# GpSimd's long pieces of work cut into small ones, and VectorE's tile table in three parts

## The chip, the cores and the metric

One core of one Trainium2 chip runs the program once per launch. The metric is the device time of a launch in microseconds (us).

## What is computed

x has 32 sequences of 128 tokens with 128 features, ctx_768 has 96 features per token. Two blocks follow each other, both on a normalised x and added to it:

```python
def _L0_xattn_ref(hidden_states, encoder_hidden_states, Wq, Wk, Wv, Wo, bo):
    ...
    scores = jnp.einsum('bhsd,bhkd->bhsk', q, k) * scale
    probs = jax.nn.softmax(scores, axis=-1)
    out = jnp.einsum('bhsk,bhkd->bhsd', probs, v)
    ...
    out = out @ Wo + bo
    return out
...
def moe_ff(x, gate_w, w1, w2, w3):
    ...
    topk_scores, topk_idx = jax.lax.top_k(scores, TOPK)
    topk_probs = jax.nn.softmax(topk_scores, axis=-1)
    ...
    h = jax.nn.silu(jnp.einsum('td,edh->eth', xf, w1)) * jnp.einsum('td,edh->eth', xf, w2)
    out_e = jnp.einsum('eth,ehd->etd', h, w3)
    out = jnp.einsum('etd,te->td', out_e, weight)
    ...
h = layernorm(x, ln1_scale, ln1_shift)
x = x + attention(h, wq, wk, wv, wo, bo)
h = layernorm(x, ln2_scale, ln2_shift)
x = x + moe_ff(h, gate_w, w1, w2, w3)
```

The first attention (A) looks from x at the context, with 16 heads of 64. The second (B) is causal inside a sequence, with 16 heads of 8. Then each token goes to 2 of 8 experts of 256 hidden features.

## The kernel before

A group is 4 sequences, so 512 tokens; there are 8 groups. The program is a pipeline over iterations it = -1 to 8, each with 16 steps s, each step with 6 gaps k. In iteration it, attention A of group it runs (one step is 4 heads of one sequence), while attention B and the routing of group it-1 are put into the gaps, and the rows of group it-2 are written to lists in memory. Iterations 2 to 6 are a loop; the others are written out. In iteration 8 no attention A is left; the experts' tiles begin there ("beats") and go on after it to the end. Each engine has its own queue, written out by hand: what stands in which gap is told by the constants at the top, and an engine works its queue strictly in order. Semaphores join the engines.

One step of attention A: TensorE makes scores (L643 to L645), VectorE their maximum (nmax_a, L1177), ScalarE the exponential (p_a, L1002), VectorE the sum (den_a, L1188) and its reciprocal (rden_a, L1192), GpSimd multiplies (p_a, L1556, `normalise_a`), TensorE transposes the result (L689) and multiplies it with the values (L729). Attention B works the same way, without GpSimd: maximum nmax_b (L1310), exponential p_b (L1075), transposes (L830), copy pt_b (L1317), product (L843), and at the end of a sequence the division (rden_b and o_b, L1323 and L1325).

Beside that, GpSimd has four long pieces. `split_moe` (L1534) cuts the weights w1 and w2 of all experts into a high and a low part, w12_hi and w12_lo, and then clears k_diag, which takes the place of the loaded weights; `list_consts` (L1559) makes constants for routing. Both stand in iteration 0 ahead of step 4. `make_rows` and `scatter_rows` write rows of tokens to the experts' lists. `pad_lists` (L1615) writes 128 padding rows behind the list of each expert, with eight indirect DMAs, in iteration 7 behind the last scatter (step 8, gap 5).

VectorE makes the routing (`start_m` L1328 and `probs_m` L1353, at step 15) and, once the lists of the first six groups are known, a table of expert tiles (`tile_table`, L1380: 13 operations on at most 128x440 elements, each waiting for the one before) in iteration 7 at step 7, gap 0. SyncE loads the first tile of the experts (`load_tile`, L547) when the table, the lists, the padding and the last scores of attention A are done; TensorE starts iteration 1 when the split weights and the cleared k_diag are there (L958).

Of the kernel before, what the change touches and what calls it, by code (L numbers as in the profile page):

```python
# [26 lines left out]
P = 128  # L27
NB = 4
# [37 lines left out]
TABLE_GAP = (7, 0)  # L66
# [3 lines left out]
HMT_GAP, GATE_GAP, RANK_GAP, EE_GAP, PROBS_GAP = (14, 5), (15, 0), (15, 4), (15, 3), (15, 4)  # L70
# [44 lines left out]
def build(nc, n_groups, x, ctx, Wq, Wk, Wv, Wo, bo_a, ln1_s, ln1_b, wq, wk, wv, wo, bo_b,  # L115
# [72 lines left out]
    with es:  # L188
# [971 lines left out]
        def _(dve):  # L1160
# [167 lines left out]
            def start_m(it, s, k):  # L1328
                if (s, k) == GATE_GAP:
# [23 lines left out]
            def probs_m(it, s, k):  # L1353
                if (s, k) == PROBS_GAP:
# [5 lines left out]
                    if (n_due := due(it - 1, 16 * 2 * NB, 0)) is not None:  # L1360
# [3 lines left out]
                                             op1=ALU.mult).then_inc(route, 1)  # L1364
                    dve.wait_ge(rank_done, it)
# [14 lines left out]
            def tile_table(p):  # L1380

                n, cap, j0 = PARTS[p][1], caps[p], p * PARTS[0][1]
# [17 lines left out]
                dve.tensor_reduce(cum[:], cum8[:], AX, ALU.add).then_inc(tab, 1)  # L1400
                dve.wait_ge(tab, p * TAB + 5)
# [3 lines left out]
                dve.tensor_reduce(e_f[:, 0:n], past[:, 0:n, :], AX, ALU.add).then_inc(tab, 1)  # L1405
                dve.wait_ge(tab, p * TAB + 7)
# [84 lines left out]
            tile_table(1)  # L1491
# [13 lines left out]
        def _(pool):  # L1505
# [28 lines left out]
            def split_moe():  # L1534

                pool.wait_ge(w_moe_in, 32)
                w_in = [moe_in[:, i, :].rearrange("d (e h) -> d e h", e=EXPERTS) for i in range(2)]
                cols = [slice(2 * P * i, 2 * P * i + 2 * P) for i in range(2)]
                for i in range(2):
                    pool.tensor_copy(w12_hi[:, :, cols[i]], w_in[i]).then_inc(moew_done, 1)  # L1540
                for i in range(2):
                    pool.wait_ge(moew_done, i + 1)
                    pool.tensor_tensor(w12_lo[:, :, cols[i]], w_in[i], f32(w12_hi[:, :, cols[i]]), ALU.subtract).then_inc(moew_done, 1)
                pool.wait_ge(moew_done, 4)
                pool.memset(f32(k_diag[:]), 0.0).then_inc(moew_done, 1)
# [69 lines left out]
            def pad_lists():  # L1615
# [5 lines left out]
                pool.wait_ge(padat_done, 2)  # L1621
                for e in range(EXPERTS):
                    pool.indirect_dma_start(lists[:, :], bass.IndirectOffsetOnAxis(ap=pad_at[:, e:e + 1], axis=0),
                                            pad_row[:], None, bounds_check=rows - 1, oob_is_err=False).then_inc(pads_in, 16)
# [116 lines left out]
```

## Time and profile before

| | us |
|---|---|
| median of 3 runs | 1138.15 |
| lowest and highest run | 1137.52, 1139.67 |
| profiled execution | 1137.67 |
| its span, first to last instruction | 1135.6 |
| TensorE busy in the span | 943.8 |
| VectorE busy | 782.9 |
| ScalarE busy | 665.1 |
| GpSimd busy | 480.2 |
| mean granted clock of TensorE, share of full | 0.94 |

Busy time is a mean over stages with different limits, so it does not tell what a change in one stage is worth. In the profile PE is TensorE, PEld its weight loads, DVE VectorE, ACT ScalarE, POOL GpSimd and SP SyncE. A name such as p_a<-p_a,rden_a says what is written from what; L1556 is a line of the kernel. "[15.48 <-POOL p_a L1556]" behind a row says that the engine was idle for 15.48 us before this instruction, and what released it. x2 means two instructions that follow each other, shown as one.

### The profile page before, as it was taken

What the parts mean: (1) busy time and instruction counts of PE and PEld (TensorE: products, weight loads), DVE (VectorE), ACT (ScalarE), POOL (GpSimd) and SP (SyncE); (2) the same over time, 40 slices, a digit from 0 to 9 for tenths busy, and PEclk for the clock granted to TensorE, in tenths of its full rate; (3) what the DMA queues carried; (4) which work ended last, traced back from release to release, by engine and by line L of the source; (5) the groups of instructions that cost most, each with busy time, mean ns of one, the idle gap of its engine ahead of it and who ended that gap; (6) DMA issues with size and microseconds to landing.
All of it is one profiled execution on the core that took longest, in us unless ns stands there. A gap on an engine that the chain in (4) does not pass through costs nothing. (4 is left out here: it accounts for less than half of the span.)

```text
span 1135.6 us, 22531 instructions
## 1 busy us (share of the span) xinstructions
PE 943.8 (83%) x6412; PEld 774.0 (68%) x6412; DVE 782.9 (69%) x2032; ACT 665.1 (59%) x2033; POOL 480.2 (42%) x687
## 2 busy tenths in 40 slices
PE   4747789978997998799879977997889877998684
PEld 3535568857875787578667866885677756886563
DVE  2426768886887788778777886788674665676563
ACT  2426667657665775577557646764664446665463
POOL 2272521255227322741364246324542255434774
PEclk8769999999999999999999999999986879999897
DMA  7000010071000100010002000100010032212173
GB/s 217 10 1 8 1 28 20 18 176 46 22 18 9 42 14 16 9 44 12 16 9 51 5 16 18 48 0 10 24 34 19 18 108 73 69 46 58 57 202 95
DMA packets 78949, 47.99 MB, mean 42 GB/s; under 512 B 11834, under 2 KB 75837, under 8 KB 78880
## 3 DMA queue, kind: packets, MB, share of 16 engines
q1 hardware_dynamic: 74080, 38.08, 13.3%
q0 software_dynamic: 4800, 9.08, 2.5%
q8 instruction: 32, 0.52, 0.2%
q14 instruction: 37, 0.30, 0.1%
HBM read 20.48 MB, written 19.17 MB: 35 GB/s over the span
## 5 line engine op out<-in xcount | busy, mean ns | idle before, releaser
L1556 POOL TENSOR_TENSOR p_a<-p_a,rden_a 128x512 f32<-128x512 f32 x128 | 133.2, 1041 | 318.0 <-DVE rden_a L1192 317.9
L1002 ACT ACTIVATE p_a<-ps_sa,nmax_a 128x128 f32<-128x128 f32 x512 | 146.2, 370 | 159.5 <-DVE nmax_a L1177 159.4
L1075 ACT ACTIVATE p_b<-ps_sb,nmax_b 128x128 f32<-128x128 f32 x372 | 107.2, 382 | 47.6 <-DVE nmax_b L1310 43.9
L1188 DVE TENSOR_REDUCE den_a<-p_a 128x4 f32<-128x512 f32 x128 | 86.9, 679 | 65.4 <-ACT p_a L1002 65.4
L843 PEld LDWEIGHTS ps_ob<-v_b,pt_b 128*128 128x128 f32 x1024 | 127.9, 196 | 0.0
L843 PE MATMUL ps_ob<-v_b,pt_b 128*128 128x9 f32 x1024 | 125.6, 250 | 0.0
L1317 DVE COPY pt_b<-ps_tb 128x512 f32<-128x512 f32 x128 | 88.4, 691 | 53.8 <-PE ps_ob L843 53.2
L729 PE MATMUL ps_oa<-pt_a,v_a 128*64 128x128 f32 x1024 | 87.7, 294 | 33.2 <-ACT pt_a L1014 33.2
L1014 ACT ACTIVATE pt_a<-ps_ta 128x512 f32<-128x512 f32 x128 | 78.2, 611 | 57.0 <-PE ps_ta L689 57.0
L1638 POOL DMA_INDIRECT picked<-ys,xt x78 | 78.8, 1011 | 76.6 <-ACT ys L1115 58.0
L1177 DVE TENSOR_REDUCE nmax_a<-ps_sa 128x4 f32<-128x512 f32 x128 | 87.8, 686 | 28.3 <-PE ps_sa L645 27.8
L689 PE MATMUL ps_ta<-ident,p_a 128*128 128x128 f32 x512 | 81.9, 285 | 20.6 <-POOL p_a L1556 20.5
L764 PE MATMUL ps_x<-wo_sb,ot_a 128*128 128x128 f32 x512 | 90.9, 303 | 8.7 <-ACT v_a L1026 5.6
L1183 DVE TENSOR_TENSOR g_lo<-ps_ga,g_hi 128x512 fp32r<-128x512 f32 x128 | 86.8, 678 | 9.1 <-ACT g_hi L1019 7.0
L729 PEld LDWEIGHTS ps_oa<-pt_a,v_a 128*64 128x64 f32 x1024 | 55.2, 140 | 54.5 <-ACT pt_a L1014 45.6
L689 PEld LDWEIGHTS ps_ta<-ident,p_a 128*128 128x128 f32 x512 | 65.8, 149 | 38.9 <-POOL p_a L1556 27.1
L1550 POOL TENSOR_TENSOR ve_b<-mv_b,eps 128x1 f32<-128x1 f32 x96 | 18.1, 189 | 171.5 <-DVE mv_b L1199 171.3
L764 PEld LDWEIGHTS ps_x<-wo_sb,ot_a 128*128 128x128 f32 x512 | 74.0, 207 | 22.7 <-ACT v_a L1026 17.2
L1019 ACT ACTIVATE g_hi<-ps_ga 128x512 fp32r<-128x512 f32 x128 | 80.2, 626 | 11.9 <-PE ps_ga L645 10.8
L830 PE MATMUL ps_tb<-ident,p_b 128*128 128x128 f32 x512 | 79.0, 278 | 0.6 <-DVE pt_b L1317 0.5
L830 PEld LDWEIGHTS ps_tb<-ident,p_b 128*128 128x128 f32 x512 | 63.8, 144 | 16.3 <-issue 4.3
L1310 DVE TENSOR_REDUCE nmax_b<-ps_sb 128x4 f32<-128x512 f32 x93 | 63.6, 684 | 15.9 <-PE ps_sb L820 15.7
(295 smaller groups left out, 2460.5 us busy)
## 6 DMA issues: line engine op xcount, KB each, us to landing
k_diag<-k_stk SPq DMA_DIRECT2D x128, 64.0 KB
xt<-lists SPq DMA_DIRECT2D x78, 66.0 KB, 1.9
lists<-pad_row SPq DMA_DIRECT2D x1, 4884.0 KB, 22.0
c<-picked SPq DMA_DIRECT2D x16, 256.0 KB, 3.5
x_in<-in_x SPq DMA_DIRECT2D x8, 256.0 KB, 2.8
moe_in<-in_L_ffn_w SPq DMA_DIRECT2D x2, 1024.0 KB, 8.9
resid<-acc SPq DMA_DIRECT2D x8, 256.0 KB, 2.4
cr<-resid SPq DMA_DIRECT2D x7, 256.0 KB, 4.2
```

The lines of the kernel that those rows point to most:

```text
L689: mm = pe.transpose(ta[:, tok(h)], p_a[:, u % 2, h, :], ident[:])
L729: mm = pe.matmul(oa[DH * (h % 2):DH * (h % 2) + DH, tok(h // 2)], v_a[:, u % 4, h, :], pt_a[:, h, :], start=True, stop=True)
L764: mm = pe.matmul(px[:, tok(0)], ot_a[:, s % 2, i, :], wo_sb[:, 2 * hq + i, :], start=(i == 0), stop=(i == 1))
L830: mm = pe.transpose(tb[:, tok(h)], p_b[:, w % 2, h, :], ident[:])
L843: mm = pe.matmul(ob[:, c:c + EB + 1], pt_b[:, h, :], v_b[:, b, Q4 * t + h, :], start=True, stop=True)
L1002: a = act.activation(p_a[:, u % 2, h, :], sa[:, tok(h)], ACT.Exp, bias=nmax_a[:, u % 2, h:h + 1])
L1075: a = act.activation(p_b[:, w % 2, h, :], (psb, sa)[b_bank(w, not live(it))][:, tok(h)], ACT.Exp, bias=nmax_b[:, w % 2, h:h + 1])
L1177: dve.tensor_reduce(nmax_a[:, u % 2, :], sa[:].rearrange("q (h k) -> q h k", h=Q4), AX, ALU.max, negate=True).then_inc(maxa_done, 1)
L1183: dve.tensor_tensor(g_lo[:, j // Q4 % 2, j % Q4, :], ga[:], f32(g_hi[:, j // Q4 % 2, j % Q4, :]), ALU.subtract).then_inc(gl_done, 1)
L1188: dve.tensor_reduce(den_a[:, u % 2, :], p_a[:, u % 2, :, :], AX, ALU.add).then_inc(dena_done, 1)
L1317: dve.tensor_copy(pt_b[:], tb[:].rearrange("p (h q) -> p h q", h=Q4)).then_inc(ptb_done, 1)
L1556: pool.tensor_tensor(p_a[:, u % 2, :, :], p_a[:, u % 2, :, :], rden_a[:, u % 2, :].unsqueeze(2).to_broadcast([P, Q4, P]), ALU.mult).then_i ...
```

## The change

The weights are split for one expert at a time, in gap 5 of steps 3 to 10 of iteration 0; k_diag is cleared in four parts in steps 11 to 14; the list constants are made in iteration -1 ahead of step 10. The padding writes are issued two to a step, in gap 5 of steps 9 to 12 of iteration 7. The tile table is cut into `table_ends` (step 8, gap 0), `table_experts` (step 11, gap 5) and `table_rows` (step 13, gap 5). In the routing two pairs of operations become one operation each, and two blocks get gaps of their own, which have the same place as before.

```diff
-TABLE_GAP = (7, 0)
+TABLE_GAPS = ((8, 0), (11, 5), (13, 5))
+PAD_STEPS = (9, 10, 11, 12)
...
-                    pe.wait_ge(moew_done, 5)
+                    pe.wait_ge(moew_done, 4 * EXPERTS + 4)
...
+                if (s, k) == INDEX_GAP:
+                    dve.wait_ge(route, (it - 1) * ROUTE + 1)
+                    dve.nop(nofuse=True)
...
-                    for i in range(2):
-                        dve.tensor_tensor(eq[:, i], iota8[:].unsqueeze(1).to_broadcast([P, NB, EXPERTS]),
-                                          if_m[:, :, i:i + 1].to_broadcast([P, NB, EXPERTS]), ALU.is_equal).then_inc(route, 1)
+                    dve.tensor_tensor(eq[:], iota8[:].unsqueeze(1).unsqueeze(1).to_broadcast([P, 2, NB, EXPERTS]),
+                                      if_m[:].rearrange("q b i -> q i b").unsqueeze(3).to_broadcast([P, 2, NB, EXPERTS]),
+                                      ALU.is_equal).then_inc(route, 2)
...
-                    for i in range(2):
-                        d = dve.tensor_tensor(pos_of[:, i], eq[:, i], pos[:], ALU.mult)
-                    d.then_inc(route, 1)
+                    dve.tensor_tensor(pos_of[:], eq[:], pos[:].unsqueeze(1).to_broadcast([P, 2, NB, EXPERTS]),
+                                      ALU.mult).then_inc(route, 1)
...
-                if isinstance(it, int) and it == PARTS[0][0] + 1 and (s, k) == TABLE_GAP:
-                    tile_table(0)
+                if isinstance(it, int) and it == PARTS[0][0] + 1 and (s, k) in TABLE_GAPS:
+                    (table_ends, table_experts, table_rows)[TABLE_GAPS.index((s, k))](0)
...
+            def split_expert(e):
+
+                if e == 0:
+                    pool.wait_ge(w_moe_in, 32)
+                w_in = [moe_in[:, i, :].rearrange("d (e h) -> d e h", e=EXPERTS)[:, e, :] for i in range(2)]
                 cols = [slice(2 * P * i, 2 * P * i + 2 * P) for i in range(2)]
                 for i in range(2):
-                    pool.tensor_copy(w12_hi[:, :, cols[i]], w_in[i]).then_inc(moew_done, 1)
+                    pool.tensor_copy(w12_hi[:, e, cols[i]], w_in[i]).then_inc(moew_done, 1)
                 for i in range(2):
...
+                    pool.wait_ge(moew_done, 4 * e + i + 1)
+                    pool.tensor_tensor(w12_lo[:, e, cols[i]], w_in[i], f32(w12_hi[:, e, cols[i]]), ALU.subtract).then_inc(moew_done, 1)
+
+            def clear_keys(q):
+
+                if q == 0:
+                    pool.wait_ge(moew_done, 4 * EXPERTS)
+                pool.memset(f32(k_diag[:, q // 2, 2 * (q % 2):2 * (q % 2) + 2]), 0.0).then_inc(moew_done, 1)
...
+            def pad_list(e):
+
+                if e == 0:
+                    pool.wait_ge(padat_done, 2)
+                pool.indirect_dma_start(lists[:, :], bass.IndirectOffsetOnAxis(ap=pad_at[:, e:e + 1], axis=0),
+                                        pad_row[:], None, bounds_check=rows - 1, oob_is_err=False).then_inc(pads_in, 16)
...
-                    if s == 4 and isinstance(it, int) and it == 0:
-                        split_moe()
+                    if s == 10 and isinstance(it, int) and it == -1:
                         list_consts()
...
-                                if isinstance(it, int) and it == PARTS[0][0] + 1 and (s, k) == SCATTER_GAPS[-1]:
-                                    pad_lists()
+                            if isinstance(it, int) and it == PARTS[0][0] + 1 and k == 5 and s in PAD_STEPS:
+                                if s == PAD_STEPS[0]:
+                                    pad_rows()
+                                for e in range(2):
+                                    pad_list(2 * PAD_STEPS.index(s) + e)
+                        if isinstance(it, int) and it == 0 and k == 5 and 3 <= s < 11:
+                            split_expert(s - 3)
+                        if isinstance(it, int) and it == 0 and k == 5 and 11 <= s < 15:
+                            clear_keys(s - 11)
```

GpSimd's queue in group 0, from p_a of step 3 on, before (w_hi and w_lo are w12_hi and w12_lo; tri_b to pad_row are list constants):

```order
L1556 TENSOR_TENSOR p_a<-p_a,rden_a 128x512
L1540 CAST w_hi<-moe_in 128x8x256 x2
L1543 TENSOR_TENSOR w_lo<-moe_in,w_hi 128x8x256 x2
L1545 MEMSET k_diag 128x4096
L1561 MEMSET tri_b 128x128
...
L1583 CAST pad_row<-pad_f 128x1
L1556 TENSOR_TENSOR p_a<-p_a,rden_a 128x512 x6
```

and from the same p_a in the change:

```order
L1576 TENSOR_TENSOR p_a<-p_a,rden_a 128x512
L1556 CAST w_hi<-moe_in 128x256 x2
L1559 TENSOR_TENSOR w_lo<-moe_in,w_hi 128x256 x2
L1576 TENSOR_TENSOR p_a<-p_a,rden_a 128x512
L1556 CAST w_hi<-moe_in 128x256 x2
L1559 TENSOR_TENSOR w_lo<-moe_in,w_hi 128x256 x2
```

The pattern repeats for eight experts. The four memsets of k_diag follow in the same way, and the constants have moved ahead of the copies of the context.

GpSimd's queue in group 7, from the last scatter of rows on, before:

```order
L1611 DMA lists<-row,dst 35072x132 x2
L1618 TENSOR_TENSOR pad_f<-run,lane 128x8
L1620 CAST pad_at<-pad_f 128x8
L1623 DMA lists<-pad_row,pad_at 35072x132 x8
L1556 TENSOR_TENSOR p_a<-p_a,rden_a 128x512 x2
```

and in the change:

```order
L1631 DMA lists<-row,dst 35072x132 x2
L1576 TENSOR_TENSOR p_a<-p_a,rden_a 128x512
L1638 TENSOR_TENSOR pad_f<-run,lane 128x8
L1640 CAST pad_at<-pad_f 128x8
L1646 DMA lists<-pad_row,pad_at 35072x132 x2
L1576 TENSOR_TENSOR p_a<-p_a,rden_a 128x512
L1646 DMA lists<-pad_row,pad_at 35072x132 x2
```

The first p_a has moved ahead of the padding, and each later pair has a p_a on either side.

VectorE's queue in group 7 of the change, where the parts of the table stand now, the second at step 11 and the third at step 13:

```order
L1241 TENSOR_TENSOR x_res<-ps_x,x_res 128x128
L1411 TENSOR_TENSOR past<-cum,tile_no 128x440
L1414 TENSOR_REDUCE e_f<-past 128x55
L1179 TENSOR_REDUCE nmax_a<-ps_sa 128x4
...
L1241 TENSOR_TENSOR x_res<-ps_x,x_res 128x128
L1420 TENSOR_TENSOR past<-past,n_tile 128x440
L1423 TENSOR_REDUCE before_f<-past 128x55
...
L1432 TENSOR_SCALAR tile_row<-row_g 128x55
L1325 RECIPROCAL rden_b<-ps_ob 128x16
L1327 TENSOR_TENSOR o_b<-ps_ob,rden_b 128x128
```

Before, all 13 operations stood in one row between nmax_a and nmax_b of step 7; the first five now stand between nmax_a and nmax_b of step 8.

## Rows read from the trace of the kernel before

**Rows 1.** Windows: start:end and length, busy us (instructions) of PE, PEld, DVE, ACT, POOL, PEclk, DMA, GB/s

```profile
60.00:80.00 20.00, 4.52 (x19) 3.53 (x21) 1.97 (x5) 2.18 (x8) 16.56 (x20) 0.63 0.00 0
...
740.00:760.00 20.00, 19.84 (x158) 17.28 (x157) 17.57 (x41) 15.31 (x51) 5.04 (x7) 1.00 0.00 0
...
860.00:880.00 20.00, 20.00 (x94) 17.47 (x94) 9.67 (x20) 8.63 (x27) 1.80 (x3) 0.57 0.00 0
```

**Rows 2.** Timeline of GpSimd, start and group 0: start us, us, line, operation [idle before]

```profile
22.90 0.61 POOL L1675 CAST ctxc_hi<-ctxn_hi 96x512 fp32r<-96x512 f32 x1 [3.15 <-DVE ctxn_lo L1228]
...
55.48 1.04 POOL L1556 TENSOR_TENSOR p_a<-p_a,rden_a 128x512 f32<-128x512 f32 x1 [2.56 <-DVE rden_a L1192]
...
56.46 3.73 POOL L1540 CAST w_hi<-moe_in 128x2048 fp32r<-128x2048 f32 x2
...
60.15 8.97 POOL L1543 TENSOR_TENSOR w_lo<-moe_in,w_hi 128x2048 fp32r<-128x2048 f32 x2
...
69.18 3.51 POOL L1545 MEMSET k_diag<- 128x4096 f32 x1
...
75.72 1.04 POOL L1556 TENSOR_TENSOR p_a<-p_a,rden_a 128x512 f32<-128x512 f32 x1
...
86.00 1.04 POOL L1556 TENSOR_TENSOR p_a<-p_a,rden_a 128x512 f32<-128x512 f32 x1 [4.36 <-DVE rden_a L1192]
...
95.06 1.04 POOL L1556 TENSOR_TENSOR p_a<-p_a,rden_a 128x512 f32<-128x512 f32 x1 [3.59 <-DVE rden_a L1192]
...
104.41 1.04 POOL L1556 TENSOR_TENSOR p_a<-p_a,rden_a 128x512 f32<-128x512 f32 x1 [1.77 <-DVE rden_a L1192]
```

**Rows 3.** Timeline of TensorE, group 0

```profile
76.81 1.12 PE L689 MATMUL ps_ta<-ident,p_a 128*128 128x128 f32 x4 [15.48 <-POOL p_a L1556]
```

**Rows 4.** Timeline of GpSimd, group 7

```profile
823.84 1.03 POOL L1556 TENSOR_TENSOR p_a<-p_a,rden_a 128x512 f32<-128x512 f32 x1 [2.65 <-DVE rden_a L1192]
...
848.31 1.01 POOL L1623 DMA_INDIRECT lists<-pad_row,pad_at  x1 [0.80 <-POOL pad_at L1620]
...
857.30 0.97 POOL L1623 DMA_INDIRECT lists<-pad_row,pad_at  x1 [0.30 <-issue]
858.29 1.05 POOL L1556 TENSOR_TENSOR p_a<-p_a,rden_a 128x512 f32<-128x512 f32 x1
...
880.33 1.04 POOL L1556 TENSOR_TENSOR p_a<-p_a,rden_a 128x512 f32<-128x512 f32 x1 [2.72 <-DVE rden_a L1192]
```

**Rows 5.** Timeline of VectorE, group 7, the table and what follows it

```profile
826.17 0.16 DVE L1390 TENSOR_TENSOR n_tok<-run,first_row 128x8 f32<-128x8 f32 x1
...
827.67 0.62 DVE L1402 TENSOR_TENSOR past<-cum,tile_no 128x440 f32<-128x440 f32 x1
...
828.96 0.62 DVE L1407 TENSOR_TENSOR past<-past,n_tile 128x440 f32<-128x440 f32 x1
...
830.96 0.68 DVE L1310 TENSOR_REDUCE nmax_b<-ps_sb 128x4 f32<-128x512 f32 x1
```

**Rows 6.** Timeline of TensorE, group 7, behind the table

```profile
832.88 0.39 PE L819 MATMUL ps_sb<-mask,ident_b 128*128 128x512 bf16 x1 [3.31 <-ACT p_b L1075]
```

**Rows 7.** Timeline of GpSimd, group 6, steps 6 and 11

```profile
712.99 1.03 POOL L1556 TENSOR_TENSOR p_a<-p_a,rden_a 128x512 f32<-128x512 f32 x1 [2.62 <-DVE rden_a L1192]
...
752.23 1.04 POOL L1556 TENSOR_TENSOR p_a<-p_a,rden_a 128x512 f32<-128x512 f32 x1 [2.00 <-DVE rden_a L1192]
```

**Rows 8.** Timeline of VectorE, group 7, steps 8 and 13

```profile
850.17 0.69 DVE L1317 COPY pt_b<-ps_tb 128x512 f32<-128x512 f32 x1 [0.61 <-PE ps_ob L843]
...
894.60 0.26 DVE L1323 RECIPROCAL rden_b<-ps_ob 128x16 f32<-128x16 f32 x1 [0.50 <-PE ps_ob L843]
```

**Rows 9.** Timeline of VectorE, routing of group 6

```profile
906.63 0.29 DVE L1346 TENSOR_TENSOR eq<-iota,if_m 128x32 f32<-128x32 f32 x2
```

**Rows 10.** Line L1288: ns min/median/max of one, first and last start, shape

```profile
L1288 DVE TENSOR_SCALAR ha<-x_in,mv_a,rs_a x32: 316/338/710, 22.2 to 774.0; 128x128 f32<-128x128 f32 x32
```

**Rows 11.** Timeline of SyncE's DMA issues, iteration 8

```profile
904.54 8.12 SPq L560 DMA_DIRECT2D xt<-lists  x8
```

More of the change, by code:

```diff
@@ L69 @@
 HBT_GAP, QK_GAP, V_GAP = (4, 0), (4, 2), (4, 2)
-HMT_GAP, GATE_GAP, RANK_GAP, EE_GAP, PROBS_GAP = (14, 5), (15, 0), (15, 4), (15, 3), (15, 4)
+HMT_GAP, GATE_GAP, INDEX_GAP, PICK_GAP = (14, 5), (15, 0), (15, 0), (15, 0)
+RANK_GAP, EE_GAP, PROBS_GAP, PLACE_GAP = (15, 4), (15, 3), (15, 4), (15, 4)
 STACK_GAPS = ((4, 5), (5, 0), (5, 2), (5, 5))
@@ L1343, in start_m @@
                     dve.tensor_copy(if_m[:], i8[:, :, 0:2]).then_inc(route, 1)
+                if (s, k) == PICK_GAP:
                     dve.wait_ge(route, (it - 1) * ROUTE + 3)
-                    for i in range(2):
-                        dve.tensor_tensor(eq[:, i], iota8[:].unsqueeze(1).to_broadcast([P, NB, EXPERTS]),
-                                          if_m[:, :, i:i + 1].to_broadcast([P, NB, EXPERTS]), ALU.is_equal).then_inc(route, 1)
+                    dve.tensor_tensor(eq[:], iota8[:].unsqueeze(1).unsqueeze(1).to_broadcast([P, 2, NB, EXPERTS]),
+                                      if_m[:].rearrange("q b i -> q i b").unsqueeze(3).to_broadcast([P, 2, NB, EXPERTS]),
+                                      ALU.is_equal).then_inc(route, 2)
                     dve.wait_ge(route, (it - 1) * ROUTE + 5)
@@ L1364, in probs_m @@
                                              op1=ALU.mult).then_inc(route, 1)
+                if (s, k) == PLACE_GAP:
                     dve.wait_ge(rank_done, it)
@@ L1378, in probs_m, with table_ends @@
                     dve.tensor_copy(dst[:], dst_f[:]).then_inc(dst_done, 1)
-            def tile_table(p):
-                n, cap, j0 = PARTS[p][1], caps[p], p * PARTS[0][1]
+            def table_ends(p):
                 steps = PARTS[p][0] * NB
@@ L1400, in tile_table, with table_experts @@
                 dve.tensor_reduce(cum[:], cum8[:], AX, ALU.add).then_inc(tab, 1)
+            def table_experts(p):
+                n = PARTS[p][1]
                 dve.wait_ge(tab, p * TAB + 5)
@@ L1405, in tile_table, with table_rows @@
                 dve.tensor_reduce(e_f[:, 0:n], past[:, 0:n, :], AX, ALU.add).then_inc(tab, 1)
+            def table_rows(p):
+                n, cap, j0 = PARTS[p][1], caps[p], p * PARTS[0][1]
                 dve.wait_ge(tab, p * TAB + 7)
@@ L1490, in _ @@
             iterations(dve, body)
-            tile_table(1)
+            table_ends(1)
+            table_experts(1)
+            table_rows(1)
             for n in range(BEATS - POST, BEATS):
@@ L1533, in _ @@
                 pool.tensor_copy(sel[:], sel_tmp[:]).then_inc(sel_made, 1)
-            def split_moe():
-                pool.wait_ge(w_moe_in, 32)
-                w_in = [moe_in[:, i, :].rearrange("d (e h) -> d e h", e=EXPERTS) for i in range(2)]
+            def split_expert(e):
+                if e == 0:
+                    pool.wait_ge(w_moe_in, 32)
+                w_in = [moe_in[:, i, :].rearrange("d (e h) -> d e h", e=EXPERTS)[:, e, :] for i in range(2)]
                 cols = [slice(2 * P * i, 2 * P * i + 2 * P) for i in range(2)]
                 for i in range(2):
-                    pool.tensor_copy(w12_hi[:, :, cols[i]], w_in[i]).then_inc(moew_done, 1)
+                    pool.tensor_copy(w12_hi[:, e, cols[i]], w_in[i]).then_inc(moew_done, 1)
                 for i in range(2):
[L1542 to L1545, printed above, removed]
+                    pool.wait_ge(moew_done, 4 * e + i + 1)
[4 more added lines that the diff above has]
+                pool.memset(f32(k_diag[:, q // 2, 2 * (q % 2):2 * (q % 2) + 2]), 0.0).then_inc(moew_done, 1)
             def root(g, i, b):
@@ L1613, in scatter_rows, with pad_rows @@
                                             oob_is_err=False).then_inc(lists_in, 16)
-            def pad_lists():
+            def pad_rows():
                 pool.wait_ge(route, ROUTE * PARTS[0][0])
@@ L1620, in pad_lists @@
                 pool.tensor_copy(pad_at[:], pad_f[:]).then_inc(padat_done, 1)
[L1621 to L1624, printed above, removed]
+            def pad_list(e):
[3 more added lines that the diff above has]
+                                        pad_row[:], None, bounds_check=rows - 1, oob_is_err=False).then_inc(pads_in, 16)
             def add_picked(g):
```

## The prediction

> **What bounds the kernel now.** I read the windows first, for the clock TensorE was granted and for the stretches in which it is idle, then the timeline of GpSimd, then that of VectorE, and last TensorE's own waits. No engine bounds the whole program. Between the projections of one group and the next TensorE has no idle time at the full clock: 19.84 of 20 us from 740 to 760 in group 6 [rows 1]. Two stretches look different. From 60 to 80 us TensorE does 4.52 us of work and GpSimd 16.56, at a granted clock of 0.63 of full; from 860 to 880 TensorE is busy for all 20 us but at 0.57, close to its lower level of 1.2 GHz [rows 1]. In the first TensorE waits, in the second it is slow. Both come from one queue: GpSimd scales the softmax of each of a group's 16 steps (p_a, L1556), and the transposes and products of that step wait for it.
>
> Group 0: p_a starts at 55.48, and then stand in GpSimd's queue two casts (3.73 us), two subtractions (8.97 us), a memset (3.51 us) and the list constants (72.69 to 75.72, so 3.03 us); the next p_a starts at 75.72 [rows 2]. TensorE's transposes of it waited 15.48 us, with GpSimd named as releaser [rows 3].
>
> Group 7: first VectorE makes the tile table, from 826.17 to 830.96, 4.79 us in one piece, with the maximum of the other attention (nmax_b) queued behind it [rows 5]. TensorE idles 3.31 us for the exponential that waits for that maximum [rows 6]. Then GpSimd issues eight padding writes, from 848.31 on and 1.28 us apart, and p_a starts only at 858.29 [rows 4]. After this the clock is low until about 878, in a stretch where TensorE is the bound [rows 1]. So a stall is paid twice there, once as waiting and once as slow matmuls.
>
> **The change, part by part.** The sum is made on the profiled execution: 1137.67 us, of which 1135.6 is span. It lies 0.5 us below the median of the runs, 1138.15.
>
> *Weight split by expert.* The same elements are cast and subtracted, now in 8 steps of group 0, each time behind p_a. One step gets two casts and two subtractions of 256 columns. The trace has no such size. A cast of 2048 columns takes 1.87 (half of 3.73), so an eighth is 0.23; one of 512 takes 0.61 [rows 2]; I take 0.35. A subtraction of 2048 takes 4.49, an eighth is 0.56; p_a with 512 columns takes 1.04; I take 0.65, nearer to the eighth, for most of it is per element. Together 2.0 us a step, between 1.6 and 3.3. The cover is GpSimd's idle time before the next p_a: 3.59 us before the one at 95.06 [rows 2], enough for either end. Only in step 9, where the next group's root stands in front, the idle time before p_a is 1.77 (at 104.41) [rows 2], so 2.0 sticks out by 0.2, times one step: **+0.2** (from -0.2 to +1.6; what is below zero is nothing).
>
> *Clearing the key blocks.* 3.51 in four parts is 0.88 each, behind p_a of steps 11 to 14: nothing, for the same idle time covers it. Without that cover it would be at most 3.51.
>
> *Constants ahead of group 0.* The 3.03 us go to where GpSimd waits 3.15 us before it copies the context at 22.90 [rows 2]. Nothing reads the constants before group 1, and the copy is first read in step 4. Nothing.
>
> *The stall of group 0 goes.* From p_a at 55.48 to p_a at 86.00 are three steps in 30.52 us. Two undisturbed steps, from 86.00 to 95.06, take 9.06, so three take 13.6 [rows 2]. This contains the slow clock after the stall. **-16.9**. Late next is what is late in every step, VectorE's sum of p_a.
>
> *The stalls of group 7 go.* From p_a of step 6 at 823.84 to that of step 11 at 880.33 are 56.49 us [rows 4]; the same five steps of group 6 take 752.23 - 712.99 = 39.24 [rows 7]. The difference holds the table, the padding and the slow clock: **-17.2**.
>
> *Padding writes two to a step* (steps 9 to 12): 2.6 us a step, the first with two small operations more, behind p_a in steps of 5.5 us and up, so nothing. Each takes its turn in the same queue of GpSimd; no scatter of rows stands behind them any more in this group.
>
> *The table in three pieces* costs again where it stands now. Its first five operations take 827.67 - 826.17 = 1.50 and stand between two maxima of step 8; VectorE is idle 0.61 us before the copy that follows there [rows 8], so 0.9 remain. The next two take 1.29 and stand before a maximum that every later operation of step 12 waits for: 1.3. The last six take 2.00 and stand before the division that ends the group's attention, where 0.50 is idle [rows 8]: 1.5. Together **+3.7**, between 0 (all in idle time of VectorE) and 4.8 (none).
>
> *Routing of each group.* Two pairs of small operations become one each, and a wait with an empty instruction is added. A pair takes 0.29 [rows 9]; one in its place takes more than nothing and less than the pair, so eight groups could gain at most 8 x 2 x 0.29 = 4.6; the empty instruction, priced by the same row, could cost 2.3. I take **0**, as the merged operation does the same elements and most of this lies beside TensorE.
>
> Sum: -16.9 + 0.2 - 17.2 + 3.7 + 0 = -30.2, so 1137.67 - 30.2 = **1107.5 us**, 30.7 below the median.
>
> **One rule against it.** Spreading GpSimd's work puts it beside VectorE's in many more steps. VectorE's normalisation of x (ha, 128x128) takes 0.316 at the least and 0.338 in the median, but 0.710 at the most [rows 10]; in group 0 the long ones are those that run while p_a does. A wait for the other engine is thus in the trace, and it ended with GpSimd's instruction. Four of these fall into the steps with a clear, at most 0.4 us each beyond now, and they are one step ahead of their reader: no term. The Trainium skill, SBUF — State Buffer, Who interferes with whom, says of the port that both engines share that the second to come is fully blocked until the first has finished. By it, blocking is per instruction, and if all of GpSimd's added time blocked VectorE the sum would be the third rival's.
>
> **The rivals.**
> *The table hides* (chance 0.10). VectorE's idle time takes the pieces; for it speaks that group 7 prepares no group 8, against it that the pieces stand before maxima on the chain. 1107.5 - 3.7 = 1103.8.
> *The clock falls in group 7 all the same* (0.15). The stretch from 860 to 880 at 0.57 with TensorE busy throughout did work that takes 20 x 0.57 = 11.4 at full clock, so 8.6 us hang on the clock alone [rows 1]. A table piece of 1.3 to 2.0 us leaves TensorE idle again, where 2 to 3 us of waiting came ahead of the low clock. For it: those waits were hardly longer. Against: the pieces are far apart. 1107.5 + 8.6 = 1116.1. The Trainium skill, TensorE: Matmul & The Clock Gate, HAM oscillation, says that idle gaps of TensorE lower its clock again and again, each time with a slow start after it; that is this rival's mechanism.
> *VectorE waits for GpSimd's pieces* (0.04). If each piece in group 0 held VectorE for its whole length, 8 x 2.0 + 4 x 0.88 = 19.5 us come back: 1127.0. Against it: it needs every operation of VectorE to wait, and at 0.338 against 0.316 even the median ha waits for next to nothing [rows 10].
> *The padding comes too late* (0.02, slower). SyncE loads the first expert tile only when all padding has landed, the table is made and the last scores are done; it does so at 904.54 [rows 11]. The last padding writes now stand behind p_a of step 12, a step after that at 880.33 [rows 4]: with 5.5 us for a step and 3.6 to issue they are out at 890, and 14 us are left. Beyond this each us delays all expert tiles. It would have to be 14 + 30 = 44 us late for the kernel to be slower than now, which nothing in the trace supports.
> *It does not do what it says* (0.03): a piece that waits on a semaphore that comes late holds p_a as before; with group 0 as now, 1107.5 + 16.9 = 1124.4.
>
> **How the numbers follow.** My forecast has 0.66; the rivals 0.10, 0.15, 0.04, 0.02 and 0.03. The range goes from 1100 (the table hidden and most of what routing can gain) to 1117 (the clock low once, and a us of the split beside it); it leaves out the last three cases, 0.09, and some of the ends. The forecast's own range is 1104 to 1112. About 0.2%, 2.3 us, is what a measurement of this kernel can tell from no change. Only the late padding ends slower: 0.02. Within 0.2% could only be several losses together: 0.02. Faster: 0.96.
>
> **What would show it.** Right: p_a of step 4 in group 0 starts about 4.6 us after that of step 3, with four short instructions behind each; the clock stays at 1.0 from 48 to 100 us; in group 7 the eight padding writes stand in pairs and five steps from 6 to 11 take about 40 us; VectorE's three table pieces are followed by at most 1.5 us of TensorE waiting each. Wrong: a p_a in group 0 that waits for GpSimd itself, a clock near 0.5 between 825 and 860 of the new time, a load of the first expert tile that waits for padding.

## The result and the profile after

The changed kernel takes 1109.01 us (median of 4 runs, 1108.91 to 1109.45) against 1137.88 before: 28.9 us less, a ratio of 0.973 (95% interval 0.9704 to 0.9755). The forecast was 1107.5, 30.7 less. The profiled execution took 1109.45, its span 1107.4, so 28.2 below the span of before. This is where the sum is checked, by the starts of p_a on GpSimd (columns: start us, us, engine, line, operation, idle before). They are the first of groups 0, 1, 2 and 7, and in group 7 those of steps 6, 11 and 15:

```profile
41.92 1.04 POOL L1576 TENSOR_TENSOR p_a<-p_a,rden_a 128x512 f32<-128x512 f32 x1 [17.66 <-DVE rden_a L1194]
...
115.93 1.04 POOL L1576 TENSOR_TENSOR p_a<-p_a,rden_a 128x512 f32<-128x512 f32 x1
...
227.10 1.04 POOL L1576 TENSOR_TENSOR p_a<-p_a,rden_a 128x512 f32<-128x512 f32 x1
...
773.10 1.04 POOL L1576 TENSOR_TENSOR p_a<-p_a,rden_a 128x512 f32<-128x512 f32 x1
...
810.53 1.04 POOL L1576 TENSOR_TENSOR p_a<-p_a,rden_a 128x512 f32<-128x512 f32 x1 [2.62 <-DVE rden_a L1194]
...
849.19 1.04 POOL L1576 TENSOR_TENSOR p_a<-p_a,rden_a 128x512 f32<-128x512 f32 x1 [1.66 <-DVE rden_a L1194]
...
878.56 1.04 POOL L1576 TENSOR_TENSOR p_a<-p_a,rden_a 128x512 f32<-128x512 f32 x1 [2.06 <-DVE rden_a L1194]
```

The same starts before: the first of groups 0, 1, 2 and 7, and that of step 15 of group 7 (those of its steps 6 and 11 stand in [rows 4]):

```profile
41.73 1.04 POOL L1556 TENSOR_TENSOR p_a<-p_a,rden_a 128x512 f32<-128x512 f32 x1 [17.67 <-DVE rden_a L1192]
...
132.22 1.04 POOL L1556 TENSOR_TENSOR p_a<-p_a,rden_a 128x512 f32<-128x512 f32 x1
...
240.71 1.04 POOL L1556 TENSOR_TENSOR p_a<-p_a,rden_a 128x512 f32<-128x512 f32 x1
...
787.12 1.04 POOL L1556 TENSOR_TENSOR p_a<-p_a,rden_a 128x512 f32<-128x512 f32 x1
...
908.04 1.04 POOL L1556 TENSOR_TENSOR p_a<-p_a,rden_a 128x512 f32<-128x512 f32 x1 [2.51 <-DVE rden_a L1192]
```

| stretch, from p_a to p_a | before, us | after | difference | forecast |
|---|---|---|---|---|
| start to group 0 | 41.73 | 41.92 | +0.2 | 0 |
| group 0 | 90.49 | 74.01 | -16.5 | -16.9 + 0.2 |
| group 1 | 108.49 | 111.17 | **+2.7** | 0 |
| groups 2 to 6 | 546.41 | 546.00 | -0.4 | 0 |
| group 7, steps 0 to 6 | 36.72 | 37.43 | +0.7 | 0 |
| group 7, steps 6 to 11 | 56.49 | 38.66 | -17.8 | -17.2 + 0.9 |
| group 7, steps 11 to 15 | 27.71 | 29.37 | +1.7 | +1.3 + 1.5 |
| to the end | 227.56 | 228.84 | +1.3 | 0 |
| span | 1135.6 | 1107.4 | -28.2 | -30.2 |

The two large terms came as forecast. What was not in the sum is the clock of group 1, and the third table piece showed a longer wait than was allowed for it. GpSimd in group 0, which answers to [rows 2]:

```profile
55.65 1.04 POOL L1576 TENSOR_TENSOR p_a<-p_a,rden_a 128x512 f32<-128x512 f32 x1 [2.55 <-DVE rden_a L1194]
56.64 0.74 POOL L1556 CAST w_hi<-moe_in 128x256 fp32r<-128x256 f32 x2
57.34 1.42 POOL L1559 TENSOR_TENSOR w_lo<-moe_in,w_hi 128x256 fp32r<-128x256 f32 x2
60.29 1.04 POOL L1576 TENSOR_TENSOR p_a<-p_a,rden_a 128x512 f32<-128x512 f32 x1 [1.53 <-DVE rden_a L1194]
...
86.42 1.41 POOL L1559 TENSOR_TENSOR w_lo<-moe_in,w_hi 128x256 fp32r<-128x256 f32 x2
87.79 1.04 POOL L1576 TENSOR_TENSOR p_a<-p_a,rden_a 128x512 f32<-128x512 f32 x1
```

One expert takes 0.74 + 1.42, some 2.1 us; behind it GpSimd still waits 1.53 for the next p_a. Only the p_a at 87.79 (after step 9) has no idle time ahead of it, so it waits for GpSimd itself, in the one step for which the sum allowed that: the step takes 5.18, before 4.92.

Group 7 on GpSimd (the padding writes in pairs), which answers to [rows 4], then SyncE's load of the first expert tile, which answers to [rows 11]:

```profile
849.19 1.04 POOL L1576 TENSOR_TENSOR p_a<-p_a,rden_a 128x512 f32<-128x512 f32 x1 [1.66 <-DVE rden_a L1194]
850.40 1.06 POOL L1646 DMA_INDIRECT lists<-pad_row,pad_at  x1 [0.17 <-issue]
...
857.67 0.97 POOL L1646 DMA_INDIRECT lists<-pad_row,pad_at  x1 [0.30 <-issue]
```

```profile
875.50 8.12 SPq L562 DMA_DIRECT2D xt<-lists  x8
```

From the end of the last write on GpSimd, 857.67 + 0.97 = 858.64, to that load are 16.9 us. The windows (columns as in [rows 1]), first two that answer to those of before, then two of 4 us in group 1 and the last steps of group 7:

```profile
60.00:80.00 20.00, 16.68 (x113) 12.55 (x114) 11.77 (x26) 11.56 (x37) 14.26 (x23) 1.00 0.00 1
...
840.00:860.00 20.00, 19.33 (x154) 16.86 (x153) 16.64 (x38) 13.01 (x44) 10.60 (x13) 1.00 0.06 22
...
121.00:125.00 4.00, 4.00 (x21) 3.22 (x17) 2.77 (x9) 0.97 (x4) 2.80 (x7) 0.70 0.00 0
...
137.00:141.00 4.00, 3.99 (x14) 3.35 (x14) 1.83 (x4) 1.67 (x4) 1.04 (x1) 0.57 0.00 0
...
866.00:886.00 20.00, 14.82 (x84) 11.34 (x84) 13.47 (x58) 6.80 (x19) 7.17 (x16) 0.62 0.20 52
```

Where the stalls were the clock is 1.00 now. The 0.62 of the last window is not new: from 895 to 915, the same steps before, it was 0.66. In group 1 its mean over 4 us falls to 0.70 and 0.57, the latter close to the lower level, 1.2 GHz (0.5 of full), in stretches that TensorE works through: steps 1 and 4 of the group take 5.89 and 9.10 us, before 4.74 and 7.51. The first product behind TensorE's wait in step 4 of group 1, before and then after, shows the same wait without and with the fall:

```profile
152.15 0.50 PE L643 MATMUL ps_sb<-hb_hi,qkw_hi 128*128 128x512 f32 x1 [2.09 <-DVE hb_lo L1294]
```

```profile
137.01 0.78 PE L645 MATMUL ps_sb<-hb_hi,qkw_hi 128*128 128x512 f32 x1 [2.10 <-DVE hb_lo L1296]
```

### The profile page after: what moved, and what is told of

Its sections match the earlier page's. It is cut to its first block and busy times, and to the rows that moved or that the text cites. A ratio compares the mean times of both kernels' runs of the same rounds, so it can differ in the third digit from the quotient of the medians.

```text
span 1107.4 us, 22514 instructions
## 1 busy us (share of the span) xinstructions
PE 938.6 (85%) x6364; PEld 770.3 (70%) x6412; DVE 781.9 (71%) x2016; ACT 662.5 (60%) x2033; POOL 484.7 (44%) x718
## 3 DMA queue, kind: packets, MB, share of 16 engines
q0 software_dynamic: 4800, 9.08, 2.5%
## 5 line engine op out<-in xcount | busy, mean ns | idle before, releaser
L845 PEld LDWEIGHTS ps_ob<-v_b,pt_b 128*128 128x128 f32 x1024 | 124.4, 192 | 0.0
L845 PE MATMUL ps_ob<-v_b,pt_b 128*128 128x9 f32 x1024 | 122.6, 247 | 0.0
L1179 DVE TENSOR_REDUCE nmax_a<-ps_sa 128x4 f32<-128x512 f32 x128 | 88.4, 691 | 28.2 <-PE ps_sa L647 27.6
L766 PE MATMUL ps_x<-wo_sb,ot_a 128*128 128x128 f32 x512 | 90.7, 303 | 10.3 <-ACT v_a L1028 7.6
L766 PEld LDWEIGHTS ps_x<-wo_sb,ot_a 128*128 128x128 f32 x512 | 73.5, 206 | 23.9 <-ACT v_a L1028 18.3
```

The lines of the kernel that those rows point to most:

```text
L766: mm = pe.matmul(px[:, tok(0)], ot_a[:, s % 2, i, :], wo_sb[:, 2 * hq + i, :], start=(i == 0), stop=(i == 1))
L845: mm = pe.matmul(ob[:, c:c + EB + 1], pt_b[:, h, :], v_b[:, b, Q4 * t + h, :], start=True, stop=True)
L1179: dve.tensor_reduce(nmax_a[:, u % 2, :], sa[:].rearrange("q (h k) -> q h k", h=Q4), AX, ALU.max, negate=True).then_inc(maxa_done, 1)
```

## The experiments

All times in us; the ratio is to the kernel before on the same chip. Each run has one trace, of one of its executions; times of steps and groups are from that trace.

| run | median (range) | ratio, 95% interval |
|---|---|---|
| g0_alone | 1123.23 (1121.98 to 1125.92) | 0.9896 (0.9871 to 0.9920) |
| pads_alone | 1125.99 (1125.81 to 1126.64) | 0.9914 (0.9893 to 0.9935) |
| table_alone | 1129.43 (1127.54 to 1131.56) | 0.9940 (0.9921 to 0.9959) |
| no_routing | 1110.12 (1104.39 to 1111.13) | 0.9760 (0.9733 to 0.9787) |
| after_again | 1106.44 (1105.88 to 1110.52) | 0.9742 (0.9721 to 0.9763) |
| table_moved | 1106.32 (1103.38 to 1108.69) | 0.9732 (0.9709 to 0.9754) |
| two_experts | 1110.92 (1107.14 to 1113.50) | 0.9767 (0.9738 to 0.9796) |
| shift_1 | 1112.49 (1109.00 to 1123.47) | 0.9788 (0.9764 to 0.9813) |
| filler | 1106.85 (1105.83 to 1107.67) | 0.9742 (0.9723 to 0.9761) |
| filler_shift | 1107.62 (1106.14 to 1108.25) | 0.9750 (0.9728 to 0.9772) |
| pads_late | 1112.98 (1109.15 to 1118.03) | 0.9793 (0.9756 to 0.9830) |
| filler_moved | 1104.29 (1102.22 to 1105.75) | 0.9726 (0.9708 to 0.9744) |

### The changes of group 0 alone

The edit is the part of the diff with split_expert, clear_keys and list_consts, put into the kernel before:

```diff
-                    if s == 4 and isinstance(it, int) and it == 0:
-                        split_moe()
+                    if s == 10 and isinstance(it, int) and it == -1:
                         list_consts()
...
+                        if isinstance(it, int) and it == 0 and k == 5 and 3 <= s < 11:
+                            split_expert(s - 3)
```

> The kernel before with the changes of group 0 alone (weights split by expert, key blocks cleared in four parts, constants ahead of group 0). My term: -16.9 + 0.2, so group 0 from its first p_a to the first p_a of group 1 goes from 90.49 to about 74.0 us. In the profile of the change group 1 became 2.7 us longer (two stretches at a granted clock near 0.66 and 0.71). Theory A, the clock falls there because group 0 ends in another way or at another time: the fall is here too, 1137.9 - 16.5 + 2.7 = about 1124. Rival B, the fall comes from another part of the change: group 1 as before, about 1121.4.

Measured: group 0 takes 73.53 and group 1 111.18 with steps of 5.91 and 9.06 at the same two places. Theory A holds: the low clock of group 1 comes with the new group 0. Group 1 takes 108.45 and 108.46 in pads_alone and table_alone, which keep the old group 0, and 110.85 to 111.20 in all seven traces that have the new one without a delay or matmuls added. Group 7, which this kernel leaves as it was, showed something else. From step 8 to 11, the stretch with the padding in one piece, it takes 31.99 where the same instructions took 36.79 before, and from step 11 to 15 it takes 29.59 where they took 27.71. So neither the length of the slow stretch behind a stall nor the last steps are fixed by the instructions of group 7.

### The padding alone, and the table alone

```diff
-                                if isinstance(it, int) and it == PARTS[0][0] + 1 and (s, k) == SCATTER_GAPS[-1]:
-                                    pad_lists()
+                            if isinstance(it, int) and it == PARTS[0][0] + 1 and k == 5 and s in PAD_STEPS:
...
```

> The kernel before with the padding writes two to a step and nothing else. From p_a of step 8 to that of step 11 group 7 took 36.79 us before, the same steps of group 6 take 26.26. Theory A, the padding's stall is paid as waiting and as slow matmuls behind it: 10.5 us go, about 1127.4. Rival B, the low clock from 860 to 878 follows from the table's stall as much: only TensorE's waiting of 2.81 us goes, about 1135.

```diff
-                if isinstance(it, int) and it == PARTS[0][0] + 1 and (s, k) == TABLE_GAP:
-                    tile_table(0)
+                if isinstance(it, int) and it == PARTS[0][0] + 1 and (s, k) in TABLE_GAPS:
+                    (table_ends, table_experts, table_rows)[TABLE_GAPS.index((s, k))](0)
```

> The kernel before with the tile table in three pieces and nothing else. From p_a of step 6 to that of step 8 group 7 took 19.70 us before, in group 6 12.98, so the table in one piece costs 6.7. Theory A: 6.7 go and the pieces give 1.7 to 3.7 back, so 3.0 to 5.0 us less, 1133 to 1135. Rival B, only TensorE's waiting of 3.31 goes and the pieces give as much back: 1138.

The steps 8 to 11 with the new padding take 25.75, with the table as it was: 11.0 less, theory A. With the table in pieces alone, steps 6 to 8 take 12.93 instead of 19.70, 6.8 less, theory A again; but the total fell by more than it says (1129.43 for 1133 to 1135), with steps 8 to 11 at 32.00 here too. As g0_alone had these 32 with the old table, they are not the table's gain. The three parts alone give 13.6 + 10.9 + 7.4 = 31.9 by their medians, more than the 28.9 of the whole. The shorter stretch behind the padding, 4.8 us, is counted in each of the three; other stretches go the other way, so this accounts for the difference in direction only.

### The routing left as it was

> The changed kernel without the change of the routing: two pairs of operations as before, no wait with an empty instruction. My term was 0, between 4.6 us gained and 2.3 lost. Theory A: within 0.5 us of 1109.0, as the loop's group is shorter by 0.08 us with the change, so 8 x 0.08 = 0.6 at the most. Rival B, the merged operations give up to 4.6: 1113.6. Rival C, the empty instruction costs: 1106.7. If the stretches of low clock in group 1 come from the routing's change, they are gone here and it takes 1106.3.

The medians don't tell it apart (1110.12; 1109.01 and 1106.44 with the change). Step 15 of group 2 takes 7.40 without the change and 7.33 with it, in group 4 7.34 and 7.28. That 0.06 to 0.07 us is not seen in whole groups: groups 2 to 6 together take 546.09 without the change, 546.00 and 546.10 (after_again) with it. So rival B and its 4.6 us are out, and the term of 0 stands. The low clock of group 1 is there without the routing's change too (steps 1 and 4 at 5.91 and 9.06).

### The changed kernel again

> The changed kernel itself, for comparison on the chip of the other runs of this set: 1109 us within 2, its steps 11 to 15 of group 7 near 29.4 us.

The median lies 2.6 below the 1109 expected, more than the 2 allowed. Steps 11 to 15 of group 7 took 28.74, step 4 of groups 1 and 7 9.03 and 9.07. The five executions lie from 1105.88 to 1110.52, wider apart than in the first measurement, so a difference of 2 us in a median is not evidence here; steps of a trace are.

### The table pieces at idle places

```diff
-TABLE_GAPS = ((8, 0), (11, 5), (13, 5))
+TABLE_GAPS = ((4, 0), (4, 5), (14, 5))
...
+                        if isinstance(it, int) and it == PARTS[0][0] + 1 and (s, k) == TABLE_GAPS[1]:
+                            table_experts(0)
                         if k == 5:
                             second_use(it, s)
```

> The changed kernel with its table pieces where VectorE is idle in the profile: the first ahead of hb_lo in step 4 (1.36 us of work, 2.54 idle), the second ahead of x_res in step 4 (1.25 in 1.61), the third behind x_res in step 14 (2.0 in 2.22). Theory A, a piece costs what TensorE waits for it where it stands now: step 11 of group 7 falls from 5.97 to about 5.45 and TensorE's wait of 2.07 ahead of the transposes of o_b to about 0.5, in all 0.5 to 2.5 us less than the changed kernel on the same chip. Rival B, these waits are hidden behind others: no difference. Rival C, the new places delay step 4: 1 to 2 us more.

First VectorE's third piece as it stands in the changed kernel, from its first operation to the division it holds up (rden_b), and TensorE's wait behind that:

```profile
863.41 0.61 DVE L1420 TENSOR_TENSOR past<-past,n_tile 128x440 f32<-128x440 f32 x1
...
865.40 0.25 DVE L1325 RECIPROCAL rden_b<-ps_ob 128x16 f32<-128x16 f32 x1
```

```profile
866.03 0.44 PE L853 MATMUL ps_tb<-ident,o_b 128*128 128x128 f32 x2 [2.07 <-DVE o_b L1327]
```

And the same wait of TensorE in this experiment, then VectorE's piece at its new place:

```profile
865.79 0.44 PE L853 MATMUL ps_tb<-ident,o_b 128*128 128x128 f32 x2 [0.68 <-DVE o_b L1327]
```

```profile
871.82 0.60 DVE L1420 TENSOR_TENSOR past<-past,n_tile 128x440 f32<-128x440 f32 x1
...
873.94 0.69 DVE L1179 TENSOR_REDUCE nmax_a<-ps_sa 128x4 f32<-128x512 f32 x1
```

The third piece had cost 2.07 - 0.68 = 1.4 us of waiting; step 13 takes 8.18 instead of 9.57, and step 11 5.51 instead of 5.97. So the pieces cost 0.5 and 1.4 at their places. Steps 13 and 14 together, where the clock and the new place of the piece count too, differ by less: 16.1 instead of 17.3. A step's length alone does not price the piece: in pads_alone, with the wait of 0.68 and no piece, step 13 took 9.26 at a clock of 0.59. The first piece cost nothing where it stood (step 8 takes 8.23, with the table elsewhere 8.25 in pads_alone); at its new place step 3 takes 7.06 for 6.84. Theory A in the steps; the medians (1106.32 and 1106.44) don't separate the two kernels.

### Two experts a step

```diff
-                        if isinstance(it, int) and it == 0 and k == 5 and 3 <= s < 11:
-                            split_expert(s - 3)
+                        if isinstance(it, int) and it == 0 and k == 5 and 3 <= s < 7:
+                            split_expert(2 * (s - 3))
+                            split_expert(2 * (s - 3) + 1)
```

> The changed kernel with two experts' weights split per step, in steps 3 to 6, none in 7 to 10. One expert takes 2.1 us and p_a 1.0, so two take 5.2 to 5.3 a step where a step takes 4.43. Theory A, GpSimd's idle time is all the cover there is: four steps of 5.2 to 5.3, and step 9 back to 4.92, so group 0 is 3 us longer. Rival B, VectorE is held as well: more than 4 us. The stretches of low clock in group 1: if they come from when group 1 begins, they may be elsewhere or gone, if from how its steps follow each other, steps 1 and 4 of group 1 take 5.9 and 9.1 as in the changed kernel.

GpSimd's timeline in this experiment:

```profile
61.17 1.03 POOL L1576 TENSOR_TENSOR p_a<-p_a,rden_a 128x512 f32<-128x512 f32 x1
...
64.93 1.41 POOL L1559 TENSOR_TENSOR w_lo<-moe_in,w_hi 128x256 fp32r<-128x256 f32 x2
66.31 1.03 POOL L1576 TENSOR_TENSOR p_a<-p_a,rden_a 128x512 f32<-128x512 f32 x1
```

Four steps of 5.12 to 5.14, no idle time before p_a, and step 9 back at 4.91: theory A, with group 0 2.1 us longer (76.16 for 74.01) where 3 were expected. The step is now GpSimd's own work, p_a and two experts. In group 1, step 1 took 5.64 and step 4 9.04, so 2 us of displacement changed little there; but step 4 of group 2 took 9.11, for 7.57 elsewhere.

### A small delay in group 0

```diff
+                    if isinstance(it, int) and it == 0 and s == 8:
+                        for i in range(2):
+                            if i:
+                                dve.wait_ge(held, i)
+                            dve.memset(v_b[:], 1.0).then_inc(held, 1)
+                        dve.wait_ge(held, 2)
                     if live(it):
                         max_a(it, s)
```

> The changed kernel with a delay of about a us on VectorE ahead of step 8 of group 0 (it writes ones over a buffer that is not yet in use, twice); all else of group 0 and group 1 stays. Theory A, the stretches of low clock in group 1 depend on when its waits come: steps 1 and 4 of group 1 change from 5.9 and 9.1 towards 4.74 and 7.5. Rival B, they follow from the rows themselves: 5.9 and 9.1 as before, and 1 us more in all.

The delay came out at 0.46 us (the step takes 5.08 for 4.62). Step 1 of group 1 is back at 4.75 (in filler_shift, the other trace with the delay, too), but step 4 stays at 9.08. In the profiled execution, one of the two of six near 1123, every group of the loop became slow: 112.0 to 112.6 for 109.2, with step 4 at 10.3. Neither theory holds as written: when the waits come matters, yet moving them did not clear group 1, and the loop was slow in this trace. The four executions of 1109 to 1114 had the same delay, so the delay alone does not decide it. TensorE in step 4 of group 3 in this run, with its windows, then the same wait of the same group in the changed kernel:

```profile
359.46 0.79 PE L646 MATMUL ps_sb<-hb_hi,qkw_hi 128*128 128x512 f32 x1 [2.50 <-DVE hb_lo L1297]
```

```profile
358.00:362.00 4.00, 2.54 (x6) 2.06 (x7) 2.02 (x4) 2.12 (x5) 1.81 (x2) 0.59 0.00 0
362.00:366.00 4.00, 4.00 (x22) 3.35 (x22) 1.75 (x3) 1.58 (x3) 0.00 (x0) 0.55 0.00 0
```

```profile
356.99 0.50 PE L645 MATMUL ps_sb<-hb_hi,qkw_hi 128*128 128x512 f32 x1 [2.49 <-DVE hb_lo L1296]
```

A wait of 2.50 us and one of 2.49, ahead of the same product: behind the one it takes 0.79 at a clock of 0.59, behind the other 0.50. In group 1 the wait was 2.09 before and 2.10 after, and the product takes 0.50 and 0.78. The length of the wait alone does not decide.

### The wait filled with matmuls

```diff
                 if (s, k) == QK_GAP:
+                    for i in range(8):
+                        pe.matmul(psb[:], ident_b[:], mask[:], start=True, stop=True)
                     pe.wait_ge(hbl_done, it)
```

> The changed kernel with eight matmuls of no use (bf16, 128x512, into the bank that the next product overwrites) where TensorE waits 2.4 us for hb_lo in step 4 of every group. Theory A, the low clock behind that wait comes from TensorE's idle time: step 4 of groups 1 and 7 takes 7.5 instead of 9.05, so 3.1 us less than the changed kernel in such a run (about 1104 to 1106); step 1 of group 1 stays at 5.9. Rival B, the low clock has another cause: 9.05 stays. Rival C, the eight matmuls (0.2 to 0.4 us each) outlast the wait: step 4 of groups 2 to 6 above 7.57, some 1 us each, 5 us more in all.

> The kernel with the delay of about a us in group 0, with the same eight matmuls. With the delay alone the profiled execution had 112.6 us in each group of the loop instead of 109.2 (step 4 at 10.3 and step 0 at 5.48 at a granted clock down to 0.55) and two of six runs took 1123. Theory A, TensorE's idle time ahead of hb_lo brings the clock down there: 109.2 in every group of the loop, no run above 1112. Rival B, the clock falls by the time alone: groups of 112 or more again, in this or another step.

TensorE in group 1 of filler (the trace kept seven of the eight records), and the window that answers to the one at 0.57:

```profile
134.72 1.67 PE L781 MATMUL ps_sb<-mask,ident_b 128*128 128x512 bf16 x7
136.75 0.50 PE L645 MATMUL ps_sb<-hb_hi,qkw_hi 128*128 128x512 f32 x1 [0.35 <-DVE hb_lo L1298]
```

```profile
137.00:141.00 4.00, 4.00 (x29) 3.35 (x29) 2.74 (x6) 2.39 (x5) 1.04 (x1) 1.00 0.00 0
```

Theory A for step 4: it takes 7.50 in groups 1 and 7, the loop stays at 109.2, and the matmuls don't outlast the wait. On the same chip without the matmuls (pads_late) it takes 8.86 and 9.03. Step 1 of group 1, expected at 5.9, took 5.20. No gain shows in the median: the ratio is that of after_again, 0.9742. The executions lie closer together (1105.83 to 1107.67; the changed kernel 1105.88 to 1110.52); that some of the changed kernel's executions go without these falls would fit, but only one of each run has a trace. With the delay, step 4 of the loop's groups takes 7.57 to 7.60 and the executions 1106.14 to 1108.25 instead of 1109.00 to 1123.47, though on another chip, and the intervals of the two ratios just touch. One fall appeared elsewhere (step 14 of group 2 at 8.45 for 7.13; that group takes 110.6), a little of rival B.

### Padding that comes late

```diff
-PAD_STEPS = (9, 10, 11, 12)
+PAD_STEPS = (12, 13, 14, 15)
```

> The changed kernel with its padding writes at steps 12 to 15 instead of 9 to 12. In the changed kernel the last is issued at 858.7, the load of the first expert tile starts at 875.5. Theory A (my rival of padding that comes too late): the last pair now stands behind p_a of step 15, at 878.6, and the load waits for it and its landing, at 882 to 884, so 7 to 9 us later, and most of it is lost at the end: 1113 to 1117. Rival B, the first tiles are not on the path that sets the end: within 2 us of the changed kernel.

GpSimd's last padding write and SyncE's first load of a tile in this experiment:

```profile
885.42 0.97 POOL L1646 DMA_INDIRECT lists<-pad_row,pad_at  x1 [0.30 <-issue]
```

```profile
888.93 8.12 SPq L562 DMA_DIRECT2D xt<-lists  x8
```

The load waits for the padding as the rival said, 13.4 us later than in the changed kernel (7 to 9 were expected; attention B's work stands between p_a of step 15 and the last pair). It starts 2.5 us behind the end of the last write, and such a write takes 2.4 from its issue to its landing. TensorE's waits for the loaded tiles grow from 2.1 to 8.8 us in all, and the way from the last p_a to the end is 233.8; in the other traces of the new padding it is 226.9 to 229.3. Theory A in the mechanism; by this one delay the price is a third to a half of a us for each us, not a whole one. The median, 1112.98, is at the low end of what was expected, over executions from 1109 to 1118.

### Both together

> The eight matmuls of no use together with the table pieces at their idle places. Theory A, the two gains lie in different steps and add: in the profiled execution step 4 of groups 1 and 7 at 7.5, step 11 of group 7 at 5.5 and steps 11 to 15 at 27.7 instead of 28.7 to 29.4; 1103 to 1105, the fastest of all. Rival B, the first table piece and the matmuls share the same wait of step 4 (the table delays hb_lo, the matmuls outlast it) and one of the two gains is lost: 1106 to 1108.

Theory A for the most part: step 4 at 7.50 and 7.52, step 11 at 5.50, a profiled execution of 1102.22 and the lowest median, 1104.29. Steps 11 to 15 took 28.19 for the 27.7 expected, as step 13 took 9.25 without a table piece in it. The intervals of its ratio and of the changed kernel's overlap, so a gain over that is likely from the steps and not shown by the total.

## Why the prediction came out as it did

**The stall of group 0.** Right: -16.5 for -16.7 (over all traces the old group 0 takes 89.9 to 90.5 and the one with an expert a step 73.5 to 75.2). The split took 2.1 us a step for 2.0, and only step 9 stuck out, by 0.26 for 0.2. two_experts shows that the cover named, GpSimd's idle time, was what hid it.

**One rule against it.** The outcome (no term) was nearly right, the bound was wrong. VectorE's normalisation of x beside the first clear, and the maximum queued behind it; then GpSimd at the same time; then the four of that line in group 0 (ns min/median/max):

```profile
92.62 1.60 DVE L1290 TENSOR_SCALAR ha<-x_in,mv_a,rs_a 128x128 f32<-128x128 f32 x1
...
93.77 1.24 DVE L1179 TENSOR_REDUCE nmax_a<-ps_sa 128x4 f32<-128x512 f32 x1
```

```profile
92.21 1.04 POOL L1576 TENSOR_TENSOR p_a<-p_a,rden_a 128x512 f32<-128x512 f32 x1 [1.31 <-DVE rden_a L1194]
93.19 0.96 POOL L1565 MEMSET k_diag<- 128x1024 f32 x1
```

```profile
L1290 DVE TENSOR_SCALAR ha<-x_in,mv_a,rs_a x4: 316/1596/1601, 92.6 to 106.5; 128x128 f32<-128x128 f32 x4
```

"At most 0.4 us each beyond now" measured 0.89 (1.60 for 0.71): ha started during p_a, GpSimd went on with its memset, and ha ended at 94.22, as that ended at 94.15. Three of the four went this way; the fourth started ahead of p_a and took 0.32. The maximum behind ha was late once, and step 11 takes 4.98 instead of 4.63. The Trainium skill, SBUF — State Buffer, Who interferes with whom, says that the waiting engine is fully blocked while the other's instruction holds the ports; the trace agrees, and here it lasted over two instructions of GpSimd in a row.

**The stalls of group 7.** Right in size (-17.8, where the sum had -17.2 and 0.9 given back by the first table piece), and paid as waiting and slow matmuls, as the single edits show: 6.8 for the table, 11.0 for the padding in pads_alone. How much of it hangs on the clock is not fixed: an unchanged group 7 gave 36.79 and 31.99 for the steps of the padding, so the rival's 8.6 us, taken from the longer of the two, was at the upper end of what these traces show.

**The table pieces.** The step that was mis-sized: 0.9 + 1.3 + 1.5 were 0, 0.5 and 1.4. The term of 3.7 is 1.9, or 1.7 by the lengths of steps 11, 13 and 14. The sign that each piece is followed by at most 1.5 us of TensorE waiting failed for the third: 2.07, of which 0.68 is there without it. The clock behind it is at 0.69 from 866 to 870, with the piece moved at 1.00; but pads_alone has a fall in this step without a piece, so this is not shown to be the rival of the low clock behind a table piece.

**The clock.** The step that failed. The sum left group 1 as it was and gave the low clock a chance only in group 7, behind the table pieces. It fell in group 1 (+2.7), behind waits that stood there before at the full clock, and g0_alone shows that this comes with the new group 0. The fall in step 1 of group 7 (5.49 for 4.74) is not the change's: pads_alone and table_alone, whose instructions are those of before up to there, take 5.70. Step 4 of group 7 was at 9.04 before, too. filler shows for step 4 that the fall needs TensorE's idle time: with the wait filled it is gone. The Trainium skill, TensorE: Matmul & The Clock Gate, HAM oscillation, says that idle gaps lower the clock again and again; the trace agrees in that the low stretches of groups 1 and 7 begin at or shortly behind waits of 1.3 to 2.5 us, but a wait of 2.49 went without one in group 3. Why one counts and another does not stays open. The +1.3 us of the last stretch is within what it varies by: 226.9 to 229.4 in the traces other than pads_late, and the 229.4 is g0_alone, without any edit there.

**Routing.** 0 forecast, and none seen in whole groups (0.06 to 0.07 us in step 15 alone).

**Padding too late.** The margin was 16.9 us from the end of the last write, some 14.4 without the 2.5 us that pads_late shows behind it; the prediction had 14. The price per us was two to three times too high by pads_late, so this rival was further off than its 44 us.

The missing 2 us of the profiled execution are thus group 1 and the start of group 7 (+3.4), the last stretch (+1.3) and the first two rows (+0.4), against steps 6 to 11 of group 7 (1.5 less than their terms, 0.9 of it the first table piece), steps 11 to 15 (1.1 less) and the loop (0.4 less). That the total came so close is in part luck: misses of 5.1 and 3.0 us offset each other.

## What to carry to other kernels

A long piece of an engine's own work that stands ahead of what others wait for is worth about its length and the slow matmuls behind it. Cut it to the idle time that the timeline shows ahead of the next waited-for instruction: 2.1 us a step were free in all steps but one, of 4.2 some 0.7 stuck out. When a stall goes, the clock of stretches that were not touched can change; it also changes with no edit near. So compare steps over several traces, not only totals.

## What the runs showed of the hardware

With a delay of 0.46 us in group 0, five loop groups took 2.8 to 3.4 us more each in the profiled execution, and two of the six executions took 1123 us where the others took 1109 to 1114. With eight matmuls without use in a wait of 2.4 us besides, none of four executions took over 1108.3, and in the three traces with these matmuls no fall stands behind that wait. Three VectorE instructions that waited beside GpSimd were not let in between two instructions of GpSimd that followed each other: 1.60 us each for 0.32.
